# A post-norm decoder on one core: a divided preparation, and five elementwise steps on GpSimd in place of VectorE

## The chip, the core and the metric

The kernel runs on one core of a Trainium2 chip. The core has TensorE (matrix products), VectorE, ScalarE (functions by table), GpSimd, and SyncE, which here only issues DMAs. Each engine works through its own instructions in order, and engines wait for each other by semaphores. The metric is the device time of one execution in microseconds (us). Before the change its median over three runs was 1279.81 us (1278.04 to 1280.41).

## The reference

Two decoder layers of width 128 over 32 sequences of 128 tokens, all float32. Each of the six sublayers is followed by a layer norm, x = norm(x + f(x)), without scale or offset:

```python
# 1 selective state space: 16 states, 256 channels
xi = silu(conv4(x @ W_in[:, :256]) + conv_b); res = x @ W_in[:, 256:]
Bm, Cm = split(xi @ W_xproj, 2); delta = softplus(xi @ W_dt + b_dt); A = -exp(A_log)
h = h * exp(delta_t * A) + delta_t * B_t * u_t;  y_t = sum(h * C_t)   # u = xi, for each t
f1 = ((y + xi * D_param) * silu(res)) @ W_out
# 2 attention over a window of 16 context tokens, 16 heads of 8
# 3 eight experts, the best two by softmax(x @ gate_w.T), and a shared one
# 4 causal self-attention, one head:  softmax(Q K^T / sqrt(128)) V
# 5 masked cross-attention to ctx, then W_merge and b_merge
# 6 feed-forward 128-512-128 with rows rounded to 8 bits and weights to -1, 0, 1, gelu between
```

## The kernel before

**Tiling.** The 32 sequences are eight groups of four (NB = 4); a tile has 128 partitions and T = 512 columns, four sequences of 128, and twice that (HALVES = 2, 1024 columns) for the 256 channels of sublayer 1.

**Stages.** Each group goes through seven layers of code: `front` (convolution, B, C, delta), `scan`, `gates`, `keys`, `window` (output of sublayer 1, sublayer 2, the router), `experts` (sublayers 3 and 4) and `cross` (5 and 6). `run` (lines 96 to 116) overlaps the groups: in a full stage it works on front of group g + 4, scan of g + 3, window of g + 2, experts of g + 1 and cross of g. Eight stages hold a scan; front(0) alone goes ahead of them, and three stages without a scan follow the last.

**Order.** On each engine a layer is a Python generator that is cut at each `yield`. The table `SLOTS` (lines 44 to 78) gives each piece a place on its engine; `together` sorts by it. So each engine's order is written out by hand, and only semaphores order the engines among themselves.

**The scan.** For each of the 16 states n: ScalarE makes decay = exp(delta * A_n) (line 895), TensorE spreads row B_n over the partitions into PSUM (533), VectorE multiplies drive = du * B_n (1208), scans state (1219), and multiplies read = state * C_n (1232), C_n from PSUM (536). GpSimd adds read into y_sum (429). decay, state and read have two buffers each, so read n waits for add n - 2, and decay n + 1 for scan n - 1. The sum starts as xi * D_param, which ScalarE writes (903); that waits for the group before to have used y_sum in its output projection (570), and decay 1 stands behind it on ScalarE.

**The steps that move.** All on VectorE: `start_group` (1195 to 1201) copies the split of B and C and forms delta = sp_abs + sp_relu and du = delta * xi for the next group, after the last read. The window layer begins with y_sum * g_res (1242), the gating of y. `weigh` (1172 to 1180) sums the self-attention's row, inverts and multiplies (1179). The cross layer forms x5b = x5 + b2 (1410), used by the merge at 1434.

**The preparation.** SyncE issues 39 loads (298 to 325), then x, ctx and the mask. TensorE, ScalarE and VectorE wait for all 39 (450, 820, 1090). Then VectorE makes the convolution's weights, eight weights are transposed (454, 825), the ternary weights are formed from their mean (461 to 469, 1100 to 1117), output weights are centred (1122 to 1136), biases are split into three bf16 parts (1142 to 1156). Only then does front(0) begin.

Of the kernel before, what the change touches and what calls it, by code (L numbers as in the profile page):

```python
# [48 lines left out]
    "pe": {  # L49
        "keys": (0, 9),  # L50
        "cross": (1, 3, 19, 23, 28, 79, 84, 85, 89, 91, 102),
        "experts": (2, 6, 10, 11, 22, 31, 33, 38, 41, 54, 57, 68, 72, 76, 77, 80, 83, 88, 95, 98, 99, 100, 110, 111, 112),
        "window": (4, 7, 13, 20, 21, 24, 29, 30, 32, 34, 37, 39, 40, 46, 48, 50, 51, 52, 53, 55, 61, 62, 65, 66, 67, 69,
            70, 75, 78, 86, 87, 90, 92, 94, 97, 101),
        "scan": (5, 8, 12, 15, 16, 25, 26, 35, 36, 43, 44, 47, 49, 56, 58, 63, 64, 71, 73, 81, 82, 93, 96, 103, 104, 105,
            106, 107, 108, 109, 113, 114),
        "gates": (14, 17, 18),
        "front": (27, 42, 45, 59, 60, 74),
    },
    "act": {  # L60
        "cross": (0, 2, 9, 18, 21, 24, 30, 39, 60, 64, 65, 67, 68, 74, 76, 77, 79, 81, 84, 86, 89, 91, 98),
        "experts": (1, 6, 17, 28, 31, 43, 52, 57, 61, 69, 72, 78, 80, 82, 87, 97, 99, 100),
        "keys": (3, 13),
        "scan": (4, 7, 10, 11, 20, 22, 33, 34, 44, 50, 51, 63, 83, 88, 95, 96, 101),
        "window": (5, 8, 16, 19, 25, 26, 27, 29, 32, 35, 36, 37, 38, 40, 45, 46, 47, 48, 53, 55, 56, 59, 62, 66, 70, 71,
            75, 85, 90, 94),
        "gates": (12, 14, 15),
        "front": (23, 41, 42, 49, 54, 58, 73, 92, 93),
    },
    "dve": {  # L70
        "window": (0, 9, 18, 19, 25, 30, 32, 33, 39, 42, 43, 44, 49, 50, 55, 56, 68, 74, 77, 79, 81, 82, 86, 88, 90),
        "scan": (1, 2, 4, 5, 8, 10, 11, 12, 13, 14, 15, 20, 22, 23, 26, 29, 31, 35, 36, 37, 38, 40, 41, 45, 47, 48, 51,
            52, 53, 58, 63, 64, 70, 72, 76, 78, 84, 89, 91, 92, 93, 94, 95, 96, 97, 98, 99, 100, 104),
# [17 lines left out]
def unused(g, **where):  # L91

    return iter(())


def run(engine, slots, front, scan, gates, keys, window, experts, cross, begin=lambda: None):

    def at_once(**layers):
        begin()
        together(slots, layers)  # L100
# [18 lines left out]
def decoder(nc, x, ctx_in, mask, W_in, conv_w, conv_b, W_xproj, W_dt, b_dt, A_log, D_param, W_out,  # L119
            xWq, xbq, xWk, xbk, xWv, xbv, xWo, xbo, gate_w, up_w, up_b, down_w, down_b, sh_up_w, sh_up_b,  # L120
            sh_down_w, sh_down_b, aWq, abq, aWk, abk, aWv, abv, W_merge, b_merge, w1, b1, w2, b2, out):
    with ExitStack() as stack:
# [964 lines left out]
        def _(dve):  # L1087
# [94 lines left out]
            def front_layer(g, first=False, beside_cross=False):  # L1182
# [9 lines left out]
                if first:  # L1192
                    start_group(0)
# [276 lines left out]
```

## Time and profile before

| | us |
|---|---|
| median of three runs | 1279.81 |
| the profiled execution | 1277.91 |
| its span, first to last instruction | 1276.4 |
| VectorE busy in it | 1065.7 |
| GpSimd busy in it | 553.4 |

The stages, cut at the end of each one's last scan:

| stage | from to (us) | length | VectorE busy |
|---|---|---|---|
| preparation, front 0 | 0 to 66 | 66.0 | 19.5 |
| scan 0 | to 144.5 | 78.5 | 76.4 |
| scan 1, window 0 | to 260.1 | 115.6 | 104.4 |
| scan 2, experts 0 | to 386.4 | 126.3 | 112.2 |
| scan 3, cross 0 | to 518.2 | 131.8 | 127.9 |
| scan 4 (loop) | to 652.4 | 134.2 | 129.8 |
| scan 5 (loop) | to 787.9 | 135.5 | 129.7 |
| scan 6 (loop) | to 922.0 | 134.1 | 129.7 |
| scan 7 | to 1060.7 | 138.7 | 128.4 |
| window 7, experts 6, cross 5 | to 1174 | 113.3 | 60.7 |
| experts 7, cross 6 | to 1230 | 56.0 | 27.4 |
| cross 7 | to 1276.4 | 46.4 | 19.7 |

Times of rows are microseconds from the first instruction unless marked ns. "Idle" behind a row is the idle time of that engine just before it, with what ended it. L1219 is line 1219 of the kernel. Busy time counts neither waits nor the issue of DMAs.

### The profile page before, as it was taken

The page shows a single profiled execution, that of the slowest core. Times are in us where ns is not written, and L with a number is a line of the kernel's source. Part 1 is how long each engine was busy: PE and PEld are TensorE (multiplying, and loading weights), DVE is VectorE, ACT ScalarE, POOL GpSimd, SP SyncE. Part 2 cuts the span into 40 slices and gives each one's busy share as a digit, 9 for nine tenths or more (in the row PEclk, how much of TensorE's full clock was granted, in tenths as well). Part 3 has the DMA queues.
Part 4 walks back from the last instruction along what each step waited for, and adds up shares of the span by engine and source line. Part 5 has one row for each costly group of instructions (what it writes and reads, how often), then busy time and mean ns, then how long its engine had stood idle before and what let it go on. Part 6 is the DMA issues. An engine that isn't in the chain of part 4 may idle for free. (4 is left out here: it accounts for less than half of the span.)

```text
span 1276.4 us, 15811 instructions
## 1 busy us (share of the span) xinstructions
PE 888.7 (70%) x5648; PEld 425.1 (33%) x5662; DVE 1065.7 (83%) x1505; ACT 809.9 (63%) x1174; POOL 553.4 (43%) x207
## 2 busy tenths in 40 slices
PE   0645378368947995689658984897487867887652
PEld 0311133123423443344323442343233333434241
DVE  2489999788999999999999999999999885555544
ACT  0255266356856797588849874878586764766633
POOL 3058677346633662456244825374527424200000
PEclk9967599578978997799869975999697867988985
DMA  6000000000000000000000000000000000000000
GB/s 149 8 8 1 8 9 2 0 9 9 1 1 8 12 2 0 25 12 1 1 25 10 0 0 16 18 0 0 0 17 12 1 0 9 12 1 11 8 9 9
DMA packets 29289, 13.56 MB, mean 11 GB/s; under 512 B 7512, under 2 KB 28848, under 8 KB 29232
## 3 DMA queue, kind: packets, MB, share of 16 engines
q1 hardware_dynamic: 21840, 10.52, 3.1%
q10 hardware_dynamic: 7392, 2.29, 0.7%
q8 instruction: 34, 0.56, 0.2%
q14 instruction: 23, 0.19, 0.1%
HBM read 10.71 MB, written 2.10 MB: 10 GB/s over the span
## 5 line engine op out<-in xcount | busy, mean ns | idle before, releaser
L429 POOL TENSOR_TENSOR y_sum<-y_sum,read 128x1024 f32<-128x1024 f32 x128 | 466.8, 3647 | 438.5 <-DVE read L1232 437.4
L1219 DVE TENSOR_TENSOR_SCAN state<-decay,drive 128x1024 f32<-128x1024 f32 x128 | 309.0, 2414 | 2.0 <-issue 1.0
L895 ACT ACTIVATE decay<-delta,a_neg 128x1016 f32<-128x1016 f32 x128 | 144.2, 1137 | 68.3 <-DVE state L1219 42.9
L1208 DVE TENSOR_TENSOR drive<-du,b_ps 128x1024 f32<-128x1024 f32 x128 | 155.6, 1215 | 10.5 <-PE b_ps L533 7.9
L816 ACT ACT_TABLE_LOAD x122 | 156.5, 1283 | 2.9 <-PEq L1460 0.8
L1232 DVE TENSOR_TENSOR read<-state,c_ps 128x1024 f32<-128x1024 f32 x128 | 155.3, 1213 | 0.7
L536 PE MATMUL c_ps<-bc_split,sel 96*128 96x512 bf16 x128 | 60.5, 472 | 119.8 <-DVE read L1232 119.6
L438 POOL TENSOR_TENSOR k_heads<-kT,head_mask 128x1280 f32<-128x1280 f32 x32 | 76.6, 2392 | 118.5 <-ACT kT L918 75.7
L687 PE MATMUL two_ps<-x,w_up 128*128 128x512 f32 x128 | 75.0, 669 | 15.9 <-DVE ak L1334 15.9
L536 PEld LDWEIGHTS c_ps<-bc_split,sel 96*128 96x128 bf16 x128 | 13.3, 104 | 187.3 <-DVE read L1232 160.3
L1334 DVE TENSOR_TENSOR ak<-aq,two_ps 128x512 f32<-128x512 f32 x64 | 43.3, 677 | 34.7 <-PE two_ps L692 34.6
L533 PE MATMUL b_ps<-bc_split,sel 96*128 96x512 bf16 x128 | 58.9, 460 | 16.7 <-DVE bc_split L1197 13.1
L982 ACT ACTIVATE aq<-two_ps,up_col 128x512 f32<-128x512 f32 x64 | 44.0, 687 | 39.3 <-PE two_ps L687 39.0
L601 PE MATMUL win_ps<-k_heads,qT 64*32 64x512 f32 x512 | 68.9, 608 | 0.0
L493 PE MATMUL last_ps<-xT,w_conv 128*128 128x512 f32 x128 | 60.9, 621 | 0.7 <-ACT xT L843 0.7
L689 PE MATMUL two_ps<-ak,w_down 128*128 128x512 f32 x112 | 60.2, 621 | 0.0
L1266 DVE TENSOR_REDUCE top<-win_ps 128x8 f32<-128x512 f32 x64 | 43.5, 679 | 17.9 <-PE win_ps L601 17.9
L610 PE MATMUL win_ps<-ident,probs 128*128 128x128 f32 x256 | 41.9, 299 | 23.7 <-ACT probs L947 23.5
L951 ACT ACTIVATE pT<-win_ps 128x512 f32<-128x512 f32 x64 | 37.6, 596 | 28.5 <-PE win_ps L610 27.9
L947 ACT ACTIVATE probs<-probs 128x512 f32<-128x512 f32 x64 | 38.0, 625 | 13.3 <-DVE probs L1268 13.0
L1268 DVE TENSOR_TENSOR probs<-win_ps,top 128x512 f32<-128x512 f32 x64 | 44.3, 692 | 2.2
L610 PEld LDWEIGHTS win_ps<-ident,probs 128*128 128x128 f32 x256 | 31.6, 151 | 41.3 <-ACT probs L947 34.3
(316 smaller groups left out, 1794.8 us busy)
## 6 DMA issues: line engine op xcount, KB each, us to landing
x_in<-in_x SPq DMA_DIRECT2D x8, 256.0 KB, 2.8
ctx_win<-in_ctx SPq DMA_DIRECT2D x8, 256.0 KB, 2.8
out_x<-out_tok SPq DMA_DIRECT2D x8, 256.0 KB, 2.2
ctx_tok<-in_ctx ACTq DMA_DIRECT2D x7, 256.0 KB, 2.9
last_tiles<-in_L_attn_conv_w SPq DMA_DIRECT2D x1, 512.0 KB
w_up<-in_L_ffn_up_w SPq DMA_DIRECT2D x1, 512.0 KB
w_down<-in_L_ffn_down_w SPq DMA_DIRECT2D x1, 512.0 KB
last_tiles<-in_L_ffn_w SPq DMA_DIRECT2D x2, 256.0 KB
```

Of the source, the lines that this page charges most:

```text
L429: pool.tensor_tensor(y_sum[:], y_sum[:], read[:, n % 2], ALU.add).then_inc(sem("y_sum"), 1)
L438: pool.tensor_tensor(k_heads[:], kT[:, b].unsqueeze(1).broadcast_to([P, PAIRS, PAD + L]), head_mask[:].unsqueeze(2).broadcast_to([P, PAIRS ...
L493: mm = pe.matmul(bank[:], w_conv[:, k, h * P:(h + 1) * P], xT[:, :, k:k + L], start=(k == 0), stop=(k == TAPS - 1))
L536: pe.matmul(c_ps[:], sel[:, NS + n], bc_split[:], start=True, stop=True).then_inc(sem("c_ps"), 1)
L601: mm = pe.matmul(win_ps[u][QB * c:QB * c + QB, :], qT[rows_u, b * L + QB * c:b * L + QB * c + QB], k_heads[rows_u, :, QB * c:QB * c + KW], ...
L610: mm = pe.transpose(win_ps[u][:, i * P:(i + 1) * P], probs[:, 2 * pair:2 * pair + 2].rearrange("p h k -> p (h k)"), ident[:])
L687: pe.matmul(two_ps[1][:], w_up[:, i - 1], x2[:], start=True, stop=True).then_inc(sem("up_ps"), 1)
L816: act.preload_act_table_set(name)
L895: act.activation(decay[:, n % 2, :, 1:], delta[:].rearrange("p h (b t) -> p (h b) t", b=NB)[:, :, 1:], ACT.Exp, scale=a_neg[:, n:n + 1]).t ...
L1208: dve.tensor_tensor(drive[:], du[:], b_ps[:].unsqueeze(1).broadcast_to(both), ALU.mult).then_inc(sem("drive"), 1)
L1219: dve.tensor_tensor_scan(state[:, n % 2].rearrange("p h t -> p (h t)"), decay[:, n % 2].rearrange("p s t -> p (s t)"), drive[:].rearrange( ...
L1232: dve.tensor_tensor(read[:, n % 2], state[:, n % 2], c_ps[:].unsqueeze(1).broadcast_to(both), ALU.mult).then_inc(sem("read"), 1)
```

## The change

It has three parts. (1) The loads are divided into those of the first group (nine with x, on SyncE's and ScalarE's queues), those of the preparation and late ones; constants are made in the same order; the preparation becomes a layer `prep` of its own, which is interleaved with front(0). (2) delta, du, the gating, the self-attention's division and x5 + b2 are issued by GpSimd; what VectorE had by its own order becomes waits. (3) All `SLOTS` are new, and ScalarE's exp/ln table is loaded at the end of a stage in place of its beginning, and before the waits of two pieces of the cross layer. The core of the diff:

```diff
@@ SLOTS, of GpSimd
-        "scan": (0, 2, 4, 5, 6, 8, 9, 11, 12, 13, 14, 15, 16, 17, 18, 19),
-        "window": (1, 3, 7, 10),
+        "window": (0, 3, 6, 9, 14),
+        "scan": (1, 2, 4, 5, 7, 8, 10, 11, 12, 13, 15, 16, 19, 21, 23, 25),
+        "cross": (17, 18),
+        "front": (20, 22),
+        "experts": (24, 26),
...
@@ run
-    at_once(front=front(0, first=True))
+    at_once(front=front(0, first=True), prep=prep())
...
@@ loads
+        front_loads = [
+            (cw_row.rearrange("p c k -> p (c k)"), rows(conv_w.rearrange("c o k -> (c o k)"))),
+            (w_dt[:], W_dt.rearrange("(h p) n -> p h n", p=P)),
+        ]
+        front_loads_act = [
+            (w_xi, W_in[:, 0:DI]), (a_neg[:], rows(A_log)), (w_x[:], W_xproj.rearrange("(h p) n -> p h n", p=P)),
+            (cb_col[:], halves(conv_b)), (bdt_col[:], halves(b_dt)), (d_col[:], halves(D_param)),
+        ]
...
@@ GpSimd
+            def front_layer(g, first=False, beside_cross=False):
+                pool.wait_ge(sem("sp_ln"), g + 1)
+                if not first:
+                    pool.wait_ge(sem("decay"), g * NS)
+                pool.tensor_tensor(delta[:], sp_abs[:], sp_relu[:], ALU.add).then_inc(sem("delta"), 1)
+                yield
+                pool.wait_ge(sem("delta"), g + 1)
+                if not first:
+                    pool.wait_ge(sem("drive"), g * NS)
+                pool.tensor_tensor(du[:], delta[:], xi[:], ALU.mult).then_inc(sem("du"), 1)
...
             def window_layer(g, first=False):
+                pool.wait_ge(sem("y_sum"), g * NS + NS)
+                pool.wait_ge(sem("g_res"), g * HALVES + HALVES)
+                pool.tensor_tensor(y_sum[:], y_sum[:], g_res[:], ALU.mult).then_inc(sem("y_gated"), 1)
...
+            def experts_layer(g, first=False):
+                pool.wait_ge(sem("self_step"), g * 3 + 3)
+                pool.tensor_tensor(self_w[:], self_w[:], self_sum[:].unsqueeze(2).broadcast_to([P, NB, L]), ALU.mult
+                                   ).then_inc(sem("self_w"), 1)
...
+            def cross_layer(g, first=False, last=False, beside_gates=True, beside_front=True):
+                pool.wait_ge(sem("x5"), g + 1)
+                pool.tensor_tensor(x5b, x5, b2_row[:].unsqueeze(1).broadcast_to([P, NB, D]), ALU.add).then_inc(sem("x5b"), 1)
...
@@ ScalarE
+            for dst, src in front_loads_act:
+                act.dma_start(dst, src, allow_slow_non_contiguous=True).then_inc(sem("front_in"), 16)
+            for dst, src in prep_loads_act:
+                act.dma_start(dst, src, allow_slow_non_contiguous=True).then_inc(sem("weights_in"), 16)
             table(EXP_LN)
-            act.wait_ge(sem("weights_in"), LOADED)
-            act.wait_ge(sem("masks"), 1)
+            act.wait_ge(sem("front_in"), FRONT_LOADED)
+            act.wait_ge(sem("front_masks"), 1)
...
@@ VectorE
-            dve.wait_ge(sem("masks"), 1)
-            dve.wait_ge(sem("weights_in"), LOADED)
+            dve.wait_ge(sem("front_masks"), 1)
...
+            def prep_layer():
+                dve.wait_ge(sem("masks"), 1)
+                dve.wait_ge(sem("weights_in"), PREP_LOADED)
...
-                if first:
-                    start_group(0)
-
-            def start_group(g):
+                yield
                 dve.wait_ge(sem("bc_next"), g + 1)
+                if not first:
+                    dve.wait_ge(sem("c_ps"), g * NS)
                 dve.tensor_copy(bc_split[:], bc_next[:]).then_inc(sem("bc_split"), 1)
-                dve.wait_ge(sem("sp_ln"), g + 1)
-                dve.tensor_tensor(delta[:], sp_abs[:], sp_relu[:], ALU.add).then_inc(sem("delta"), 1)
-                dve.wait_ge(sem("delta"), g + 1)
-                dve.tensor_tensor(du[:], delta[:], xi[:], ALU.mult).then_inc(sem("du"), 1)
...
-                dve.tensor_tensor(x5b, x5, b2_row[:].unsqueeze(1).broadcast_to([P, NB, D]), ALU.add)
```

The new order of the full stage, read from the slots (A, S, D, R: add, scan, drive, read of step n). GpSimd: gating, A0, A1, heads 0, A2, A3, heads 1, A4, A5, heads 2, A6 to A9, heads 3, A10, A11, bias, A12, delta, A13, du, A14, division, A15 ("heads" is line 438, the keys by heads). VectorE at the end of the stage: R12, S13, three additions of b1 (1421), D14, attention of block 3, the fourth, R13, S14, the residual of sublayer 2, D15, the maximum of h (1425), R14, x2 (normalised), the router's logits and its two-best choice, the rounding of h, S15, the self-attention's shift, the router's weights, the self-attention's sum, R15, the split of B and C, the merge (1434) with its statistics, the residual of sublayer 4, the rounding rests, the output, x4; then D0, S0, D1, R0, S1. TensorE in the first stage: x transposed, convolution, B and C, the transposes of weights, the means, delta, then the rest of the preparation. ScalarE at the start of a full stage: ctx, y's start, decay 1, decay 2.

## Rows read from the trace of the kernel before

**Rows 1.** Page, part 1: busy us, share of the span, instructions of each engine.

```profile
PE 888.7 (70%) x5648; PEld 425.1 (33%) x5662; DVE 1065.7 (83%) x1505; ACT 809.9 (63%) x1174; POOL 553.4 (43%) x207
```

**Rows 2.** Stretches: length, then each engine's busy us, granted clock, DMA share, GB/s.

```profile
0.00:66.00 66.00, 19.88 (x54) 9.73 (x54) 19.52 (x60) 12.87 (x23) 11.21 (x47) 1.00 0.31 76
...
66.00:144.50 78.50, 35.61 (x70) 11.54 (x70) 76.44 (x53) 37.02 (x40) 62.01 (x15) 0.66 0.01 4
...
518.20:652.40 134.20, 104.09 (x703) 50.31 (x705) 129.77 (x182) 100.82 (x146) 66.03 (x21) 0.88 0.03 9
...
1060.70:1174.00 113.30, 92.77 (x665) 46.99 (x668) 60.68 (x154) 74.93 (x121) 13.81 (x6) 0.88 0.03 8
```

**Rows 3.** Timeline of VectorE, start: start us, us, instruction, idle time before it.

```profile
25.34 0.23 DVE L1091 CAST ident_b<-ident 128x128 bf16<-128x128 f32 x1 [25.34 <-DMA last_tiles<-in_L_ffn_w]
...
28.13 2.17 DVE L1097 TENSOR_TENSOR w_conv<-last_tiles 128x256 f32<-128x256 f32 x4
...
47.51 0.28 DVE L1156 CAST bias_split<-last_tiles 32x256 bf16<-32x256 f32 x1
...
67.70 1.23 DVE L1199 TENSOR_TENSOR delta<-sp_abs,sp_relu 128x1024 f32<-128x1024 f32 x1 [0.88 <-ACT sp_abs L873]
...
71.48 2.29 DVE L1219 TENSOR_TENSOR_SCAN state<-decay,drive 128x1024 f32<-128x1024 f32 x1
```

**Rows 4.** Timeline of TensorE and its weight loads, start to the first convolution.

```profile
31.96 0.29 PEld L454 LDWEIGHTS win_ps<-ident,last_tiles 128*128 128x128 f32 x2 [31.96 <-issue]
...
35.46 0.57 PE L462 MATMUL win_ps<-out_bias,mean_w 128*128 128x3 f32 x2
...
46.68 8.69 PE L493 MATMUL last_ps<-xT,w_conv 128*128 128x512 f32 x16 [0.75 <-ACT xT L843]
```

**Rows 5.** Timeline of SyncE's DMA queue: the first weight load and that of x.

```profile
0.83 0.39 SPq L325 DMA_DIRECT2D last_tiles<-in_L_attn_W_in  x1
...
19.96 0.43 SPq L340 DMA_DIRECT2D x_in<-in_x  x1
```

**Rows 6.** Stretches of 2 us during the loading of the weights.

```profile
2.00:4.00 2.00, 0.00 (x0) 0.00 (x0) 0.00 (x0) 0.11 (x1) 2.00 (x9) 1.00 0.93 282
...
10.00:12.00 2.00, 0.00 (x0) 0.00 (x0) 0.00 (x0) 0.00 (x0) 1.18 (x6) 1.00 0.25 49
```

**Rows 7.** Instructions of the add and the scan: ns min/median/max, first and last start.

```profile
L429 POOL TENSOR_TENSOR y_sum<-y_sum,read x128: 2342/4272/4304, 76.2 to 1063.0; 128x1024 f32<-128x1024 f32 x128
...
L1219 DVE TENSOR_TENSOR_SCAN state<-decay,drive x128: 2272/2284/4376, 71.5 to 1058.4; 128x1024 f32<-128x1024 f32 x128
```

**Rows 8.** Timeline of VectorE in a full stage of the loop.

```profile
525.09 1.23 DVE L1201 TENSOR_TENSOR du<-delta,xi 128x1024 f32<-128x1024 f32 x1
...
527.42 1.22 DVE L1242 TENSOR_TENSOR y_sum<-y_sum,g_res 128x1024 f32<-128x1024 f32 x1
...
528.55 1.21 DVE L1208 TENSOR_TENSOR drive<-du,b_ps 128x1024 f32<-128x1024 f32 x1
...
535.69 2.44 DVE L1169 TENSOR_TENSOR last_tiles<-last_tiles,cross_top 128x512 f32<-128x512 f32 x1
...
549.03 4.29 DVE L1219 TENSOR_TENSOR_SCAN state<-decay,drive 128x1024 f32<-128x1024 f32 x1
...
566.89 0.69 DVE L1410 TENSOR_TENSOR last_tiles<-last_tiles,b_row 128x512 f32<-128x512 f32 x1
...
634.69 0.69 DVE L1179 TENSOR_TENSOR self_w<-self_w,self_sum 128x512 f32<-128x512 f32 x1
```

**Rows 9.** Timeline of GpSimd in that stage: the add at the long scan.

```profile
548.81 2.36 POOL L429 TENSOR_TENSOR y_sum<-y_sum,read 128x1024 f32<-128x1024 f32 x1
```

**Rows 10.** Timeline of VectorE after the last scan: the router's maximum.

```profile
1144.26 0.19 DVE L1283 TENSOR_REDUCE lg_top<-win_ps 128x4 f32<-128x32 f32 x1 [1.15 <-PE win_ps L662]
```

**Rows 11.** Timeline of ScalarE in the full stage: y's start and decay 1.

```profile
532.40 1.33 ACT L903 ACTIVATE y_sum<-xi,d_col 128x512 f32<-128x512 f32 x2 [0.93 <-PE win_ps L572]
...
537.58 1.14 ACT L895 ACTIVATE decay<-delta,a_neg 128x1016 f32<-128x1016 f32 x1
```

More of the change, by code:

```diff
@@ L88, in together, with unused, run @@
         assert more == (left[name] > 0), name
-def unused(g, **where):
+def unused(*group, **where):
     return iter(())
-def run(engine, slots, front, scan, gates, keys, window, experts, cross, begin=lambda: None):
+def run(engine, slots, front, scan, gates, keys, window, experts, cross, prep, finish=lambda: None):
     def at_once(**layers):
-        begin()
         together(slots, layers)
-    at_once(front=front(0, first=True))
+        finish()
+    at_once(front=front(0, first=True), prep=prep())
     at_once(scan=scan(0, first=True), gates=gates(0, first=True), front=front(1))
@@ L314, in decoder @@
-        LOADED = 16 * len(loads)
+            (w_down[:], down_w.rearrange("e h d -> h e d")),
+        ]
+        late_loads = [
+            (w_res[:], W_in[:, DI:2 * DI]), (xbq_col[:], col(xbq)), (xbk_col[:], col(xbk)),
+            (abq_col[:], col(abq)), (abk_col[:], col(abk)), (shu_col[:], col(sh_up_b)), (sh_up[:], sh_up_w),
+            (w_up[:], up_w.rearrange("e d h -> d e h")), (b1_row[:], rows(b1)), (b2_row[:], rows(b2)),
+        ]
+        FRONT_LOADED = 16 * (len(front_loads) + len(front_loads_act))
@@ L364, in _ @@
             pool.memset(ident[:], 0.0)
+            pool.memset(sel_f[:], 0.0)
             pool.memset(mean_w[:], 1.0 / D)
+            pool.memset(one_col[:], 1.0)
+            pool.memset(eps_ln[:], EPS_LN)
+            pool.memset(xT[:], 0.0).then_inc(sem("const_step"), 1)
+            pool.wait_ge(sem("const_step"), 1)
+            pool.affine_select(out=ident[:], in_=ident[:], compare_op=ALU.not_equal, fill=1.0, base=0,
+                               pattern=[[-1, P]], channel_multiplier=1).then_inc(sem("const_step"), 1)
+            for part in range(3):
+                pool.wait_ge(sem("const_step"), 2 + part)
+                mm = pool.affine_select(out=sel_f[:], in_=sel_f[:], compare_op=ALU.not_equal, fill=1.0, base=-32 * part,
+                                        pattern=[[-1, 32]], channel_multiplier=1)
+                mm.then_inc(sem("const_step"), 1) if part < 2 else mm.then_inc(sem("front_masks"), 1)
+            pool.wait_ge(sem("front_masks"), 1)
+            pool.memset(decay[:], 0.0).then_inc(sem("front_masks"), 1)
             pool.memset(ones, 1.0)
-            pool.memset(sel_f[:], 0.0)
             pool.memset(band, 0.0)
@@ L1053, in cross_layer @@
                 yield
+                table(EXP_LN)
                 act.wait_ge(sem("ss1"), g + 1)
@@ L1229, in scan_layer @@
                     dve.wait_ge(sem("state"), g * NS + n + 1)
-                    if n >= 2:
+                    if n >= 2 or not first:
                         dve.wait_ge(sem("y_sum"), g * NS + n - 1)
```

340 lines of the change are left out of this document (177 added, 163 removed).

## The prediction, made before the changed kernel was run

> **What bounds the kernel now.** I read the busy times first, then the stages, the start, and last the two engines that the change shifts work between. VectorE is busy 83% of the span, more than any other engine [rows 1], but that is a mean over three regimes, which the table by stage separates [rows 2]. In the first 66 us VectorE works 19.5 us: nothing is scanned yet. From 66 us on every stage that holds a scan is VectorE's: 76.4 of 78.5 us in the first such stage and 129.8 of 134.2 in a full one of the loop. After the last scan it falls to 60.7 of 113.3 us, and there chains of short steps across engines set the time. So an instruction taken off VectorE pays in the middle, an earlier first scan pays in full, and at the end only what lies on the chain counts.
>
> The start, in order of time [rows 3, 4]: VectorE's first instruction waits until 25.34 us for the last weight load. 39 loads go out on SyncE's queue, one every 0.49 us, and that of x follows at 19.96 [rows 5]; with small loads in the queue the DMA engines were used only a quarter of the time [rows 6]. The weights' preparation then takes until 47.8 us, the first convolution starts at 46.68, the first scan at 71.48.
>
> In the middle VectorE and GpSimd hold each other up. GpSimd's add into y takes 2.34 us at its shortest and 4.27 at the median; a scan 2.28 at the median and 4.38 at most [rows 7]. The long scan at 549.03 (4.29 us) began 0.22 us after an add that took 2.36 us, and it ended 2.01 us late: it ran once the add had ended [rows 8, 9]. The subtraction at 535.69 lost 1.75 us of its 2.44 in the same way, against 0.69 for a step of its width [rows 8]. I read it as one resource that GpSimd and VectorE instructions with two SBUF inputs take in turn: whoever comes second waits for the whole of the other. Instructions with a PSUM input (drive, read, the shifts of the scores) run beside an add.
>
> **The change part by part.**
>
> *The divided preparation.* x and the nine loads that the first group needs go first, three on SyncE's queue and six on ScalarE's. At 0.49 us each the last of the six goes out at 3.8 us. They are 1.2 MB; at the 250 to 280 GB/s of a busy queue that is 4.5 us of transfer, so I put their landing at 7 to 8 us. VectorE then needs 2.6 us for the convolution's weights (2.17 us for the products at 28.13 [rows 3], and 0.4 for a copy behind them). ScalarE issues 17 loads, to 9.2 us, loads a table and copies x, near 11.3 us. First convolution: 12 us (estimate; 11 to 15) for 46.68. From there to the first scan it was 24.8 us [rows 3, 4]. Two things lengthen this. TensorE's order puts the transposes of the weights and the two means ahead of the delta matmuls: 31.96 to 36.03 us before [rows 4], so 4.1 us, 4.5 with the hand-over. And delta and du now come from GpSimd, at 2.35 us each (the shortest add of the same shape) for 1.23: 2.3 us more. VectorE's own 11.7 us of preparation (from the means at 36.03 to 47.8 [rows 3, 4]) lie beside that: they start when the means are there, 16 us after the convolution's start, and end about 30 after it, just as du does. So the first scan comes 31.6 us after the convolution, at 43.6 for 71.5: **27.9 us gained**, 24.5 to 30 with the bounds of 11 and 15 us and a little waiting. Cover: if VectorE's preparation runs late, every microsecond goes on this sum.
>
> *Five steps moved.* On VectorE delta took 1.23 us, du 1.23, the gating 1.22, the division and the bias 0.69 each [rows 3, 8]: 5.06 us per group. An instruction's record overlaps the next by about 0.09 us where nothing is waited for (the gating starts at 527.42, the next drive at 528.55), so from start to start the last three are worth 1.13, 0.6 and 0.6, and the group 4.8 us. If nothing replaced them, seven scan stages would give about 31 us: delta and du seven times, 2.46 each (17.2), the gating seven times (7.9), the division in five and the bias in four (5.5).
>
> On GpSimd each 1024-column step costs 2.35 to 4.3 us, free or behind a scan [rows 7]; a 512-column one is not in the trace: half of 2.35 at least, 2.35 at most, I take 1.3, as these instructions go by columns. That is 9.7 us more per group on an engine busy 66 of 134.2 us, so its total is no bound [rows 2]. Its place is: in two thirds of the steps an add runs in the 2.3 us of drive and read, right up to the next scan. Reading both orders of the full stage, delta falls beside three PSUM-fed additions of b1, du beside the maximum of h, the division and the gating beside the end of the stage; there windows of 5 us or more are free, and I cost the hold-ups at no more than before, when a subtraction and a scan lost 3.8 us in such a stage [rows 8].
>
> What comes late instead: normalising x2 now has nothing between it and the router's logits, which cost 1.15 us of idle time where this pair stood alone [rows 10], and the exponential behind it another 0.8; the residual of self-attention waits 0.3 us for a division that is slower and on another engine. Together 2.3 us of new waiting, of 4.8 saved: **2.5 us per full stage**, four of them, 10 us (bounds +0.5 and -7 us a stage, by the hold-ups of two more or two fewer 2 us steps).
>
> In the first scan stage VectorE and the shared resource are both full: delta and du put 4.7 us into gaps that have no room. The 2.5 us that VectorE is spared at the stage's end come back as held scans: 0. In the next two, the gating on GpSimd queues behind the last add; y's start, and behind it on ScalarE the decay of step 1 (at 532.40 and 537.58 in the loop [rows 11]), waits for it, and so does scan 1; I take 2 and 2.5 us gained of 3.6 and 4.2. The stage of the last scan loses no delta and du: 2.4. After it the gating no longer stands behind normalising x4 (1 us), the bias leaves the chain of the last groups (0.6 each for two), and the division adds 0.7: 1.5, within 3 either way.
>
> *Waits and order.* du and delta wait for the last drive and decay of the group before; behind them on GpSimd stand the adds of steps 13 and 14, and VectorE's read two steps later waits for those. The merge waits for the bias, which is done long before. Table loads of ScalarE move, two more in a full stage; ScalarE has 33 us idle there [rows 2]. The changed order of all slots is in the waits above.
>
> **Sum**, against the profiled execution's 1277.9 us (span 1276.4, 1.5 around it; it lies 1.9 under the median of the runs, 1279.8): 27.9 + 0 + 2 + 2.5 + 10 + 2.4 + 1.5 = 46.3. **1232 us**.
>
> **Rivals.**
>
> *All of it pays* (1200 to 1218). The 31 us are had, and some of the 2 us hold-ups go, since the new order leaves more room between an add and the next scan: 1277.9 - 27.9 - 31 = 1219, less a few of the holds. For it: VectorE is at 97% in the full stage. Against: the router's wait.
>
> *Only the start pays* (1244 to 1258, centre 1250). Delta, du and the gating each hold a scan or a normalisation for 2 us, as the add at 548.81 did [rows 9]: 6 us for 4.8. For it: 16 scans of 2.28 and 16 adds of 2.35 us alone take 74 of the 134 us. The Trainium skill (Perfetto Trace Analysis, Optimizing Scalar/DVE Operations) has this as a rule: GpSimd and VectorE share an SBUF read port, so that moving work between the two might not help. The trace bears out the sharing [rows 7 to 9]; whether the moves fall into gaps is what the order decides.
>
> *The start does not move as far* (1256 to 1275). ScalarE's 17 issues block behind full rings, or the first loads share the engines with the later ones, and the convolution starts at 25 us or later: half of the 28 us. Against: one queue took 39 loads at 0.49 us each on average [rows 5].
>
> *Slower* (1280 to 1300). GpSimd takes its work strictly in order, so that the division, which waits for VectorE's sum, holds the last add, that holds the gating, and that y's start, decay 1 and scan 1 of the next group. It decides against the change from 4.8 + 27.9 / 7 = 8.8 us of new idle time per group. My count has almost none: the gating ends some 5 us after the last read (the division's rest, 2.35 and 2.35). From the gating's end to y's start it took 3.8 us before (528.6 to 532.40 [rows 8, 11]), here some 6.7, since the projection stands on TensorE behind the sums for x4; with 1.33 us for y's start and 1.14 for the decay [rows 11] scan 1 may start at 14.2. VectorE comes to it after 8.6 us of the stage's tail and 6.0 us of drive, scan 0, drive and read, at 14.6. So 9 us would have to be missing in that chain.
>
> **Chances.** Forecast 55% (1218 to 1244), all of it 18%, only the start 16%, half the start 7%, slower 4%. The range 1207 to 1255 leaves out the outer part of the second case and the last two. A difference under 0.2%, some 2.5 us, can't be told from none: faster 0.95, same 0.01, slower 0.04.
>
> **What would show it.** The first convolution near 12 us and first scan near 43.6. VectorE's busy time lower by 8 x 5 = 40 us, GpSimd's higher by 75 or more. The loop's stage at 131 to 132 us with about 1 us of idle time before the router's maximum and its sum, and no more than two long scans or shifts per stage. Wrong would be: a first scan past 47 us; new idle time before scan 1 or before read; scans of 4.3 us at steps 13 to 15.

## The result

The changed kernel takes 1265.31 us at the median (1262.56 to 1265.49), the kernel before 1279.68 in the same runs: a ratio of 0.9882, 95% interval 0.9868 to 0.9895. It is faster, but by 14.4 us and not by the 46 forecast, and 1265.3 lies above the range (1207 to 1255). The profiled execution took 1262.56 us, its span 1260.8.

The page's first part after the change, against [rows 1]:

```profile
PE 911.6 (72%) x5654; PEld 432.3 (34%) x5662; DVE 1018.9 (81%) x1465; ACT 829.1 (66%) x1190; POOL 646.4 (51%) x247
```

VectorE is relieved of 46.8 us, more than the 40 forecast, and GpSimd has 93 more. The work moved as meant; the time did not follow. Three stages of the changed kernel, to set against [rows 2] (columns: length, busy time and instructions of each engine, granted clock, DMA): the first scan stage, the one behind it, and a full one.

```profile
47.50:124.50 77.00, 34.23 (x68) 11.22 (x68) 76.48 (x49) 38.58 (x39) 66.67 (x17) 0.66 0.01 4
124.50:246.00 121.50, 80.56 (x534) 33.23 (x534) 96.73 (x90) 60.61 (x79) 80.53 (x24) 0.70 0.02 5
510.20:644.80 134.60, 107.93 (x704) 51.70 (x703) 122.35 (x178) 102.82 (x148) 77.91 (x25) 0.87 0.03 9
```

In the full stage VectorE works 122.35 us for 129.8 before, in 134.6 us for 134.2: what it saved, it now waits. The table has every stage, cut at the ends of the last scans, in us of one profiled execution each; the three columns on the right are experiments told below.

| | before | after | forecast change | change | preparation alone | moves, old order | new order, no moves |
|---|---|---|---|---|---|---|---|
| start to first scan | 71.5 | 47.5 | -27.9 | -24.0 | 44.6 | 44.2 | 47.0 |
| scan stage 0 | 73.0 | 77.0 | 0 | +4.0 | 73.0 | 77.0 | 77.4 |
| stage 1 | 115.6 | 121.5 | -2 | +5.9 | 122.2 | 122.7 | 118.3 |
| stage 2 | 126.3 | 127.3 | -2.5 | +1.0 | 126.3 | 131.8 | 124.5 |
| stage 3 | 131.8 | 136.9 | -2.5 | +5.1 | 131.8 | 138.7 | 146.0 |
| stage 4 (loop) | 134.2 | 134.6 | -2.5 | +0.4 | 134.2 | 140.9 | 144.6 |
| stage 5 (loop) | 135.5 | 134.1 | -2.5 | -1.4 | 135.4 | 140.5 | 142.2 |
| stage 6 (loop) | 134.1 | 136.7 | -2.5 | +2.6 | 134.0 | 141.8 | 144.4 |
| stage 7, last scan | 138.7 | 130.3 | -2.4 | -8.4 | 139.0 | 139.5 | 133.7 |
| behind it | 215.7 | 214.9 | -1.5 | -0.8 | 215.4 | 215.2 | 223.5 |
| span | 1276.4 | 1260.8 | -46.3 | -15.6 | 1255.8 | 1292.3 | 1301.6 |

Where it went can be read in three places. At the start (timeline of TensorE, GpSimd and VectorE; columns: start, length, engine, line and operation):

```profile
12.18 10.10 PE L550 MATMUL last_ps<-xT,w_conv 128*128 128x512 f32 x16 [6.19 <-ACT xT L909]
41.23 1.02 DVE L1229 CAST bias_split<-last_tiles 96x256 bf16<-96x256 f32 x1
42.19 2.36 POOL L452 TENSOR_TENSOR du<-delta,xi 128x1024 f32<-128x1024 f32 x1
43.19 1.63 DVE L1234 TENSOR_TENSOR last_tiles<-last_tiles,bias_split 96x256 f32<-96x256 f32 x1
46.23 1.22 DVE L1279 TENSOR_TENSOR drive<-du,b_ps 128x1024 f32<-128x1024 f32 x1
47.49 2.29 DVE L1290 TENSOR_TENSOR_SCAN state<-decay,drive 128x1024 f32<-128x1024 f32 x1
```

The convolution starts at 12.18 us, as forecast. But du is done at 44.55, and the first drive begins at 46.23: VectorE is still splitting biases. Two of these steps were held: the cast, which ends 0.14 us after GpSimd's delta (39.77 to 42.11), and the subtraction at 43.19 beside du. In the preparation alone (experiment 1), with both on VectorE, they take 0.23 and 0.42 us. At the end of scan stage 0 (GpSimd and VectorE):

```profile
113.44 2.34 POOL L447 TENSOR_TENSOR delta<-sp_abs,sp_relu 128x1024 f32<-128x1024 f32 x1
120.04 2.34 POOL L452 TENSOR_TENSOR du<-delta,xi 128x1024 f32<-128x1024 f32 x1
...
113.63 4.30 DVE L1290 TENSOR_TENSOR_SCAN state<-decay,drive 128x1024 f32<-128x1024 f32 x1
120.23 4.30 DVE L1290 TENSOR_TENSOR_SCAN state<-decay,drive 128x1024 f32<-128x1024 f32 x1
```

Both moved steps begin 0.19 us ahead of a scan, which then takes 4.30 us for 2.28: twice 2.0 us, the stage's whole 4.0. And in the full stage (list of VectorE's waits; columns: total, times, longest):

```profile
DVE ak L1398 <- PE two_ps L749: 2.1, 2, 1.8
DVE lg_top L1347 <- PE win_ps L719: 2.0, 1, 2.0
DVE norm L1317 <- PE win_ps L675: 1.9, 1, 1.9
DVE top L1330 <- PE win_ps L658: 1.5, 2, 1.3
DVE last_tiles L1487 <- PE last_ps L846: 1.4, 1, 1.4
DVE resid_win L1335 <- PE win_ps L711: 0.6, 1, 0.6
```

Six readers of TensorE's results wait 9.5 us (the first line is hid_w, whose tile bears another name here). Before, the list of this stage held 2.0 us in all. Only the second line, the router's, was in the forecast, with 1.15 us.

### The profile page after: what moved, and what is told of

Read it like the earlier page. It is cut to its first block, busy times and chain, and to the rows that moved or that the text cites. A ratio compares the mean times of both kernels' runs of the same rounds, so it can differ in the third digit from the quotient of the medians.

```text
span 1260.8 us, 15888 instructions
## 1 busy us (share of the span) xinstructions
PE 911.6 (72%) x5654; PEld 432.3 (34%) x5662; DVE 1018.9 (81%) x1465; ACT 829.1 (66%) x1190; POOL 646.4 (51%) x247
## 4 chain that ended last, share of the span: by engine, by line
PE 38%; ACT 31%; DVE 18%; issue 9%; POOL 2%; ACTq 1%; another core or an unknown queue 0%; DVEq 0%; POOLq 0%
ACT L873 8%; ACT decay L962 5%; DVE state L1290 4%; PE win_ps L649 3%; DVE read L1303 3%; PE win_ps L667 3%; PE last_ps L564 3%; PE win_ps L658 2%; ACT L962 2%; PE last_ps L550 2%; PE two_ps L744 2%; ACT aq L1049 2%; DVE drive L1279 2%; POOL y_sum L463 2%; ACT hqT L1146 2%
## 5 line engine op out<-in xcount | busy, mean ns | idle before, releaser
L463 POOL TENSOR_TENSOR y_sum<-y_sum,read 128x1024 f32<-128x1024 f32 x128 | 480.3, 3753 | 214.9 <-DVE read L1303 212.7
L1290 DVE TENSOR_TENSOR_SCAN state<-decay,drive 128x1024 f32<-128x1024 f32 x128 | 302.7, 2365 | 0.6
L962 ACT ACTIVATE decay<-delta,a_neg 128x1016 f32<-128x1016 f32 x128 | 142.8, 1135 | 44.4 <-DVE state L1290 41.1
L667 PE MATMUL win_ps<-ident,probs 128*128 128x128 f32 x256 | 50.3, 341 | 55.3 <-ACT probs L1014 55.3
L744 PE MATMUL two_ps<-x,w_up 128*128 128x512 f32 x128 | 71.2, 638 | 5.8 <-DVE ak L1398 5.8
L481 POOL TENSOR_TENSOR self_w<-self_w,self_sum 128x512 f32<-128x512 f32 x8 | 8.3, 1041 | 129.1 <-DVE self_sum L1412 129.1
L667 PEld LDWEIGHTS win_ps<-ident,probs 128*128 128x128 f32 x256 | 36.0, 171 | 79.7 <-ACT probs L1014 77.5
L746 PE MATMUL two_ps<-ak,w_down 128*128 128x512 f32 x112 | 57.2, 592 | 0.0
L1007 ACT ACTIVATE v_blk<-win_ps 64x256 f32<-64x256 f32 x32 | 12.3, 385 | 58.1 <-PE win_ps L649 58.1
```

The costliest lines, as they stand in the source:

```text
L463: pool.tensor_tensor(y_sum[:], y_sum[:], read[:, n % 2], ALU.add).then_inc(sem("y_sum"), 1)
L667: mm = pe.transpose(win_ps[u][:, i * P:(i + 1) * P], probs[:, 2 * pair:2 * pair + 2].rearrange("p h k -> p (h k)"), ident[:])
L744: pe.matmul(two_ps[1][:], w_up[:, i - 1], x2[:], start=True, stop=True).then_inc(sem("up_ps"), 1)
L962: act.activation(decay[:, n % 2, :, 1:], delta[:].rearrange("p h (b t) -> p (h b) t", b=NB)[:, :, 1:], ACT.Exp, scale=a_neg[:, n:n + 1]).t ...
L1290: dve.tensor_tensor_scan(state[:, n % 2].rearrange("p h t -> p (h t)"), decay[:, n % 2].rearrange("p s t -> p (s t)"), drive[:].rearrange( ...
```

## The experiments

The edits are given shortened, partly in words. Three theories, which the expectations call A, B and C, stood against each other: the new order loses what the moves gave (A), the moves themselves give nothing (B), or chains through TensorE end last in any order (C).

**1. The preparation alone**: slots of the kernel before, with the new preparation's pieces set between those of `front` as in the change.

```diff
- pool: delta, du, gating, division, bias     (back on dve, at their old places)
- SLOTS of the change
+ SLOTS of before, "prep" between the pieces of "front"
```

> The divided preparation alone, with the order of all slots of the kernel before and all five steps on VectorE. Both theories agree here, and the run is the base for the others: the changed kernel's first scan stands 24.0 us earlier (47.5 for 71.5 us), and with delta and du of the first group back on VectorE it should come some 2 us earlier still, at about 45. If that is passed on in full: 1279.7 - 26 = 1254 us. If the first scan stages give part of it back, as they seem to in the changed kernel (+4.0 in the first one): 1258 to 1262. Above 1265 the preparation would be where the changed kernel lost.

1254.52 us (1248.38 to 1263.4), ratio 0.9809, 0.9753 to 0.9865. By the medians some 24 us are gained, so everything else in the change costs 1265.3 - 1254.5 = 10.8 us net. That size is rough: the interval of this ratio is 7 us to either side, and one of the four runs (1263.4) lies above the changed kernel's fastest. The first scan starts at 44.6. Stage 1 gives 6.6 back (122.2 for 115.6), and later stages stand as before. For that, the same stretch of work in this kernel and in the one before (windows; columns as above):

```profile
156.00:169.00 13.00, 12.91 (x75) 4.80 (x76) 7.87 (x10) 4.37 (x7) 8.75 (x3) 0.50 0.00 1
```

```profile
183.00:196.00 13.00, 13.00 (x65) 5.78 (x64) 11.80 (x12) 4.79 (x7) 10.35 (x4) 1.00 0.00 0
```

TensorE was granted its low level, 1.2 GHz, here and its high one, 2.4 GHz, there, and VectorE waits 4.8 us for one spread behind the convolution, which cost it 1.0 before. Ahead of the stretch TensorE had waited alike, 3.36 us for ScalarE here and 3.65 there; why the level differs was not tried. The runs of this kernel spread roughly with the mean granted clock: spans of 1246.6 us at 0.831, 1249.8 at 0.828, 1255.8 at 0.820 and 1261.6 at 0.821.

**2 and 3. The two halves of the rest.** Two: the moves in the old order. Three: the new order with all steps on VectorE.

```diff
# 2  SLOTS of before, GpSimd: gating, add 0 .. add 7, bias, .. add 11, division, add 12, delta, add 13, du, add 14, add 15
# 3  SLOTS of the change; dve: gating ahead of drive 0, delta and du behind read 14, division and bias at their inputs
```

> Divided preparation and all five moved steps, but the slots of the kernel before on TensorE, ScalarE and VectorE; on GpSimd the gating goes first, the bias after the add of step 7, the division after that of step 11, delta and du after those of steps 12 and 13. Theory A (the moves pay and the new order of the slots loses it again: some 8 us of new waits for TensorE's results in a full stage): clearly below the run with the preparation alone, by 15 to 20 us, about 1236. Theory B (the moves themselves give nothing, because GpSimd's steps hold VectorE's up, or because the gating and delta come later): no lower than the preparation alone, 1254 to 1262. Theory C (with VectorE relieved the chains through TensorE end last in any order): a few us below the preparation alone, about 1250, with new idle time before the same readers as in the changed kernel.

> Divided preparation and the changed kernel's order of slots on TensorE, ScalarE and VectorE, with all five steps on VectorE (the gating ahead of the first drive, delta and du behind the read of step 14, division and bias where their input is made). Theory A (the order loses): well above the run with the preparation alone, by 10 to 25 us, 1265 to 1280, with idle time of VectorE of some 8 us in a full stage. Theory B (the moves lose): at or below the preparation alone, about 1250 to 1255. Theory C (chains through TensorE): VectorE is busy 5 us more per stage and idle less, 1255 to 1265.

Two: 1293.72 us, ratio 1.011 (1.0083 to 1.0136), 39 us above the preparation alone. Three: 1302.05, ratio 1.0165 (1.0125 to 1.0206), 47.5 above it. So theories A and B both held, each in its own half, and both with a larger loss than forecast: the moves lose in the old order, and the order loses without the moves. Together they lose 10.8. A full stage of the preparation alone, of two and of three:

```profile
497.80:631.90 134.10, 104.37 (x705) 50.35 (x705) 129.68 (x181) 100.85 (x146) 65.99 (x21) 0.88 0.03 9
```

```profile
514.40:655.30 140.90, 106.92 (x706) 51.67 (x705) 132.52 (x177) 100.90 (x146) 77.65 (x26) 0.84 0.03 9
```

```profile
513.30:657.80 144.50, 109.14 (x708) 51.83 (x706) 130.08 (x182) 103.33 (x148) 69.09 (x20) 0.87 0.03 9
```

In two, VectorE lost 5.06 us of instructions and is busy 2.8 us more: the others run longer. That is less than half of the 6.8 us that the stage lost; the rest is idle time, 8.4 us for 4.4. In three it is busy as before and idle 14.4 us for 4.4. Its waits:

```profile
DVE ak L1388 <- PE two_ps L723: 3.8, 3, 3.2
DVE top L1320 <- PE win_ps L632: 2.1, 1, 2.1
DVE lg_top L1337 <- PE win_ps L693: 2.0, 1, 2.0
```

The same readers as in the changed kernel, with no step moved: the waits belong to the order.

**4, 6, 7, 8. One move at a time**, in the old order.

```diff
# 4  GpSimd: .. add 12, delta, add 13, du, add 14, add 15
# 6  GpSimd: .. add 14, add 15, delta, du
# 7  GpSimd: gating, add 0, ..
# 8  GpSimd: .. add 7, bias, .. add 11, division, ..
```

> Divided preparation, the order of the kernel before, and only delta and du on GpSimd, after the adds of steps 12 and 13. By my prices seven times 2.46 us leave VectorE: 17 us below the preparation alone if nothing comes in their place (theory A), about 1238; with a hold of 2 us for each of the two (theory B) 4 x 7 = 28 against 17, some 5 to 10 us above it; theory C: half of the gain or less, 1246 to 1254.

> As the run with only delta and du on GpSimd in the old order (1281.7 us), but both stand behind the stage's last add on GpSimd instead of between the adds of steps 12 to 15. If the 27 us that this move cost were scans and other steps of VectorE held by GpSimd (and reads held behind the waiting delta), they go: at the stage's end VectorE runs steps fed from PSUM, and the two take 4.7 us of its 8.6 us there. Then at or below the preparation alone: 1240 to 1255. If the move itself costs (du comes later than VectorE wants it wherever it stands): 1265 to 1285, with idle time ahead of the first drive.

> Divided preparation, the order of the kernel before, and only the gating of y on GpSimd. By my price eight times 1.13 us leave VectorE: 1246 us. If GpSimd's 2.35 us (for 1.22) put the next group's start of y and its scan 1 later, or hold the first scans: 1254 to 1262. All four moved steps together cost 39 us in this order and delta with du 27 of them, so gating, division and bias should share 12 us of loss if the costs add.

> Divided preparation, the order of the kernel before, and only the self-attention's division (behind the add of step 11 on GpSimd) and the bias of x5 (behind that of step 7). By my price 0.6 us each in five and four stages: 1249 us. If each holds a step of VectorE for its 1.0 to 1.3 us, or holds the adds and with them the reads while it waits for its input: 1254 to 1262.

Four: 1281.71 us; six: 1278.96; seven: 1266.69; eight: 1259.1 (1247.82 to 1260.33), which with its ratio of 0.9811 (0.9762 to 0.9859) can't be told from the preparation alone. 27, 12 and 5 us add up to 44, near two's 39. Six and eight lie within one of their forecasts (1265 to 1285, 1254 to 1262); four and seven lost more than any of theirs. In four, GpSimd and VectorE:

```profile
635.47 2.34 POOL L447 TENSOR_TENSOR delta<-sp_abs,sp_relu 128x1024 f32<-128x1024 f32 x1
642.06 2.34 POOL L452 TENSOR_TENSOR du<-delta,xi 128x1024 f32<-128x1024 f32 x1
...
635.75 4.20 DVE L1276 TENSOR_TENSOR_SCAN state<-decay,drive 128x1024 f32<-128x1024 f32 x1
642.35 4.21 DVE L1276 TENSOR_TENSOR_SCAN state<-decay,drive 128x1024 f32<-128x1024 f32 x1
```

In six they stand at the stage's end, where I had expected only PSUM-fed steps. There they hold the output's normalisation, four instructions that take 1.22 us together in the preparation alone and 5.44 here:

```profile
509.59 2.35 POOL L447 TENSOR_TENSOR delta<-sp_abs,sp_relu 128x1024 f32<-128x1024 f32 x1
512.02 2.35 POOL L452 TENSOR_TENSOR du<-delta,xi 128x1024 f32<-128x1024 f32 x1
...
509.26 5.44 DVE L1430 TENSOR_SCALAR out_tok<-last_tiles,mv,rs 128x128 f32<-128x128 f32 x4
```

In seven the gating holds the same normalisation by 2.0 us. So in the old order a 1024-column step saves VectorE 1.2 us and holds one of its instructions for about 2, at each place that was tried. That is not the whole loss. In stage 4 VectorE's busy time grew by 1.5 us in four, 1.9 in six and 0.9 in seven, and its idle time by 2.4, 0.8 and 1.9: in four 2.9 us ahead of one normalisation that waits for ScalarE, in seven 1.3 ahead of a drive. What sets this part was not isolated.

**9. Presence alone**: a GpSimd step that no one needs, where seven put the gating; the gating stays on VectorE.

```diff
+ pool.wait_ge(sem("y_sum"), g * NS + NS)
+ pool.tensor_tensor(beside[:], w_conv[:], w_conv[:], ALU.mult)      # 1024 columns
```

> The preparation alone, with one more GpSimd product of 1024 columns per group, of two inputs in SBUF and into a tile that nobody reads, ahead of the stage's first add, where the moved gating stood; the gating itself stays on VectorE, and the output is unchanged. It asks what the GpSimd instruction costs by its mere presence. Theory B as the traces now suggest it (a step moved to GpSimd saves VectorE 1.2 us and holds one VectorE step of two SBUF inputs for 2.0 us): eight times about 2.0, 1254.5 + 16 = 1270 us, with one more held step of VectorE in each stage. If the gating lost its 12 us by coming later, and not by holding VectorE: 1254 to 1257.

1268.32 us (1267.56 to 1268.99): 13.8 above the preparation alone, 1.7 per group. It is shorter than a step with float32 output, and the hold is shorter with it:

```profile
505.56 1.89 POOL L457 TENSOR_TENSOR beside<-w_conv 128x1024 bf16<-128x1024 f32 x1
...
505.12 2.94 DVE L1428 TENSOR_SCALAR out_tok<-last_tiles,mv,rs 128x128 f32<-128x128 f32 x4
```

Presence is thus the price of the hold. Seven spares VectorE 1.2 x 8 us that nine doesn't, holds it some 0.3 x 8 longer, and ended only 1.6 below it; so some 6 us go elsewhere, to the gating's later end as I read it, which was not isolated. Seven's runs spread from 1260.9 to 1273.5, so the 6 us are rough.

**5 and 10. Exchanging slots where the changed kernel waits.** Ten uses five's slots up to the loop's end, the changed kernel's own behind it.

```diff
- D5 hid_w1 top0 R4 S5       + D5 R4 hid_w1 top0 S5
- resid_two att2 D12 bc_mid quant1 bc_rest2    + resid_two bc_mid quant1 bc_rest2 att2 D12
- top6 top7 D13 x3 R12       + top6 D13 R12 top7 x3       (TensorE: c12 b13 ahead of var2)
- hpre1 hpre2 D14 att3 hpre3 R13    + hpre1 D14 R13 hpre2 att3 hpre3
- x2 logits gate quant2      + x2 quant2 logits gate      (ScalarE: likewise)
```

> The changed kernel with a few slots exchanged so that VectorE has other work at hand where it waited for TensorE in the full stage: read 4 ahead of the second hid_w (1.84 us of idle time there), the split of the first group's B and C and the quantisation of x5 ahead of the attention's division (1.92), drive 13 and read 12 ahead of the last maximum (1.31; on TensorE their spreads go ahead of the variance), drive 14 and read 13 ahead of the third addition of b1 (1.40), and the quantisation of h between x2 and the router's logits (1.97). Theory A (the order of the slots loses what the moves gave, and these waits are what it loses): 5 to 8 us less in each of some five stages, 1265 - 30 = 1235, at least below 1250. Theory C (the chains through TensorE end last whatever stands between): the waits move to the next reader and the time stays within 5 us of 1265.

> The run with the exchanged slots (1266.7 us) had its last scan's end 5.9 us earlier than the changed kernel and gave back 8.8 after it. Here the exchanged slots stand up to the loop's end, the changed kernel's own from the last scan stage on. If the exchanged slots gain what the stages show: 1265 - 6 = 1258, up to 1262. If the loss behind the last scan stood in for the gain (chains merely shifted): 1265.

Five: 1266.68 us (ratio 0.9902, 0.9884 to 0.9921). Ten: 1265.15 (1261.78 to 1269.12). Neither differs from the changed kernel, as theory C forecast for five; ten's gain of 6 us did not come. Five's full stage:

```profile
505.20:638.90 133.70, 104.69 (x704) 49.88 (x705) 124.41 (x177) 103.34 (x149) 73.86 (x25) 0.91 0.03 9
```

Of the five targeted waits, 8.9 us, 2.1 are left, and idle time fell from 12.25 to 9.3 us, but VectorE is busy 2.1 us longer: where it no longer waits, it is held, most in a normalisation (1.07 us) and a cast (0.87).

**11. The first two groups' delta and du back on VectorE**, in the changed kernel.

```diff
+ if first: make_delta(0)                       # behind bc_split
+ if first and n == NS - 2: make_delta(1)       # behind read 14
```

> The changed kernel with delta and du of the first two groups back on VectorE: at the start, and behind the read of step 14 of the first scan stage. The first scan stage lasted 77.0 us in the changed kernel with two scans held for 2 us each, and 73.0 without one held with the preparation alone. If delta and du on GpSimd hold those two scans: back to 73 + 2.5 for the two steps on VectorE, and a first scan at about 45 for 47.5: 1265 - 4 = 1261 us. If the holds come from GpSimd's adds as such: 79.5 and no gain, 1265 or more.

1259.88 us (1258.27 to 1264.88), ratio 0.9863 (0.9829 to 0.9896): 5.4 us below the changed kernel, near the 4 expected, though the intervals overlap. Of this the start gave 3.2 (first scan at 44.3 for 47.5). No scan is held any more in scan stage 0, yet it lasts 77.4 us, not 75.5, because now GpSimd's add holds du:

```profile
116.24 3.25 DVE L1285 TENSOR_TENSOR du<-delta,xi 128x1024 f32<-128x1024 f32 x1
```

**12. A version from the parts**: the preparation alone to the loop's end, from the last scan stage on the changed kernel's order and moves.

```diff
+ slots = SLOTS_LAST                            # in run, ahead of the stage of scan(G - 1)
+ if moved(g, G - 2): gating on pool            # likewise division from G - 3, bias from G - 4
```

> The preparation alone (old order, all on VectorE) up to the loop's end; from the last scan stage on the changed kernel's order with gating, division and bias on GpSimd. That stage took 130.3 us in the changed kernel for 139.0 with the preparation alone, and what follows it 215 in both. If these 8.7 us belong to the stage's order: 1254.5 - 8.7 = 1246 us. If they depend on what the stage before leaves behind: 1250 to 1256.

1251.94 us (1250.61 to 1262.86), ratio 0.9825, 0.9786 to 0.9864: the lowest median of all, though the preparation alone lies within its interval, and the 1246 us of the first expectation were not reached. In the profile the last scan stage took 128.3 us for 139.0 and the part behind it 219.9 for 215.4.

**13 and 14. Stage 1's long wait.** In the changed kernel, TensorE and VectorE:

```profile
133.50 3.78 PE L627 MATMUL win_ps<-y_sum,w_out 128*128 128x512 f32 x4 [5.59 <-POOL y_sum L468]
138.24 0.38 PE L590 MATMUL b_ps<-bc_split,sel 96*128 96x512 bf16 x1
...
138.73 1.22 DVE L1279 TENSOR_TENSOR drive<-du,b_ps 128x1024 f32<-128x1024 f32 x1 [7.42 <-PE b_ps L590]
```

The spread for drive 1 is queued on TensorE behind the output projection, which waits for GpSimd's gating. Thirteen changes that queue, fourteen does so on top of eleven.

```diff
- pe:  wout, b1, c1, b2        + pe:  b1, c1, b2, wout
- act: y_start, decay 1, 2     + act: decay 1, 2, y_start
```

> The changed kernel with the spreads for drives 1 and 2 and read 1 ahead of the output projection on TensorE, and decays 1 and 2 ahead of y's start on ScalarE. In the changed kernel's second stage drive 1 stood 7.4 us behind that projection, which waited for GpSimd's gating, and in the third stage drives waited 5.6 us. If that queue is the cause of the miss of those two stages: 6 to 12 us off them, 1265 - 9 = 1256. In the full stages no such wait was there, and nothing should change. If the wait only moves on to read 2, which needs the first add and so y's start: 1262 to 1266.

> The same, with delta and du of the first two groups on VectorE besides (that alone: 1259.9 us). If the two gains add: 1259.9 - 9 = 1251. If both take out the same wait: 1256 to 1260.

Thirteen: 1290.85 us, ratio 1.0092 (1.0072 to 1.0113); fourteen: 1293.42. Stage 1 did become shorter, 118.5 us for 121.5, but stages 3 to 7 lost 34 us: there the projection now stands behind a spread that waits for read 0, y's start and the projection's square follow late on ScalarE, and the spread for drive 3 is queued behind their variance (TensorE and VectorE in stage 4):

```profile
530.06 0.61 PE L594 MATMUL c_ps<-bc_split,sel 96*128 96x512 bf16 x1 [4.52 <-DVE read L1308]
...
539.78 1.10 PE L500 MATMUL win_ps<-squares_scan,mean_w 128*128 128x512 f32 x2 [2.74 <-ACT resid_scan L997]
...
541.47 1.22 DVE L1284 TENSOR_TENSOR drive<-du,b_ps 128x1024 f32<-128x1024 f32 x1 [4.59 <-PE b_ps L591]
```

My expectation that the full stages would not change fell, and with it both forecasts of fourteen (1251, 1256 to 1260).

**15 and 16. TensorE's work or latency?** Three of the convolution's four taps are left out, in the changed kernel and in the preparation alone as the control.

```diff
- for k in range(TAPS):
+ for k in (TAPS - 1,):
```

> The changed kernel with three of the convolution's four taps left out (the output is not the reference's): 6 matmuls of 512 columns less on TensorE, 5.5 us of 108 in a full stage at the high clock, about twice that at the low one. If the waits of its full stage (12.3 us idle) are TensorE's work queued ahead of what VectorE wants, 3 to 5 us of them go in each stage: 1265 - 30 = 1235, and less in the control. If they are latency from engine to engine (maximum, exponential, transposes, products, division): 1258 to 1265, with the same waits.

> The control: the preparation alone with the same three taps left out (the output is not the reference's). VectorE is idle 4.4 us in its full stage, of which TensorE's results end little, so the loop should not change; the start loses some 4 us of convolution, and the second stage, which waits 4.8 us for a spread behind the convolution at the low clock, may lose up to 5: 1254.5 - 4 to 1254.5 - 10 = 1245 to 1250.

Fifteen: 1261.08 us (1257.74 to 1263.32), sixteen 1252.23 (1251.36 to 1258.76, for 1245 to 1250 forecast): 4.2 and 2.3 less, the second within the spread. In the changed kernel that came from the start alone (first scan at 41.1 for 47.5 us, scan stage 0 at 77.0 as before); the full stages got no shorter (137.8, 135.0 and 136.5 for 134.6, 134.1 and 136.7). The control's loop stages got some 2 us longer (136.0 for 134.2). Fifteen's waits:

```profile
DVE ak L1398 <- PE two_ps L749: 4.9, 2, 4.7
DVE lg_top L1347 <- PE win_ps L719: 2.0, 1, 2.0
DVE norm L1317 <- PE win_ps L675: 1.5, 1, 1.5
```

So the waits do not simply follow the amount of TensorE's work ahead of them. With less of it the granted clock also fell (mean 0.808 for 0.828, and 0.802 for 0.82 in the control), which may hide a gain, so latency across the engines is the reading that remains, and not shown by itself.

## Why the prediction was wrong

By its own steps:

- **The start**, 27.9 forecast, 24.0 measured. The convolution came when said. From there to the first scan it took 35.3 us for 31.6: I had VectorE's preparation end "just as du does", and it ended 1.7 us later, with two of its steps held by delta and du for 2.0 us together. And the convolution took 10.10 us for 8.69 [rows 4], at the same granted clock of 1.00; in the preparation alone it took 8.53, and why it was longer here is open. The cover named there failed as described, and the sign for it, a first scan past 47 us, appeared.
- **Scan stage 0**, 0 forecast, +4.0 measured. The step saw that the gaps were full and let the holds cost the 2.5 us that VectorE is spared. They cost 4.0, in the scans of steps 14 and 15, and what is spared lies behind the last scan, in the next stage.
- **Stages 1 and 2**, 4.5 gained by forecast, 6.9 lost, with the cause shown in part. I named the chain by the gating, for y's start and decay 1, and left out TensorE's queue: the spread for drive 1 stands behind the projection (7.42 us of waiting in stage 1, 3.25 in stage 2). In stage 2 the projection waited for a ScalarE copy behind a step of the router's weights, 0.69 us elsewhere, that the gating (251.24 to 253.65) held (VectorE and TensorE):

```profile
251.47 2.71 DVE L1391 TENSOR_TENSOR att<-attT,qT 96x512 f32<-96x512 f32 x1
254.99 3.75 PE L627 MATMUL win_ps<-y_sum,w_out 128*128 128x512 f32 x4 [3.25 <-ACT comb_split L1040]
```

But taking the spread out of that queue gave back only 3.0 of stage 1's 5.9 us (thirteen), and the preparation alone, with the gating on VectorE, loses 6.6 there. The rival of the in-order GpSimd, to which I gave 4% for the loop, is not what happens: no division stands ahead of the gating in these two stages, and scan 1 follows read 0 without a wait.
- **The four full stages**, 10 gained by forecast, 6.7 lost: the largest miss. The sentence that failed is "The changed order of all slots is in the waits above", with 2.3 us of new waiting. VectorE's idle time rose by 7.8 us in stage 4 (12.25 for 4.43), and five of the six waits listed above were not in my count. The saving of 4.8 was right, and the holds were even fewer than assumed: instructions lasting over 0.6 us too long sum to 0.9 us for 3.8 before. Busy time fell by 7.4 us and waiting took all of it. With no step moved, the new order alone has 14.4 us of idle time there (experiment 3). Stage 3 lost most, 5.1 us; its idle time rose from 3.9 to 18.6, and the longest wait is the residual of self-attention behind the moved division, to which I gave 0.3 us; it waited 0.8 before and 2.4 in the new order without moves (timeline of VectorE):

```profile
383.57 0.75 DVE L1415 SCALAR_TENSOR_TENSOR resid_two<-two_ps,out_bias,x 128x512 f32<-128x512 f32 x1 [3.58 <-PE two_ps L784]
```

- **The last scan stage** gained 8.4 for 2.4, **what follows** 0.8 for 1.5.

By its number the result lies in the range of "The start does not move as far" (1256 to 1275), but by chance: the convolution came at 12.18 us, not at 25. By its mechanism "Only the start pays" (1244 to 1258) was nearest, and half of that is shown: in the old order a moved 1024-column step holds VectorE for 2 us and saves 1.2, so the moves by themselves lose, with idle time on top. The Trainium skill's rule that moving work between GpSimd and VectorE might not help (Perfetto Trace Analysis, Optimizing Scalar/DVE Operations) agrees with experiments 4, 6 and 7, where it costs 27, 24 and 12 us. What that rival lacked is the second half: the changed kernel's order removes the holds, and pays for it in waits (experiment 3). I treated order and moves as one edit with one price list; on top of the preparation each alone costs 39 and 48 us, the pair 11.

Open stay the latency of each wait in the new order, the idle time that the moves add in the old one, and why TensorE's clock stood low in stage 1 with the early start.

## What to carry to other kernels

Where two engines take turns at one resource, price a moved step at its full length on the slower engine, as a hold of whatever the other one wants next, and not at the time it saves; nine's needless step measures that price directly. Here it was a lower bound, as idle time came on top. When a change rewrites a static order, its waits can't be read from the old trace at the pairs that one happens to notice: walk the whole new order for each reader of another engine's result, and widen the range by what the old order's slack was hiding. Measure the divided parts singly: here one of them alone was better than the whole, by the medians.

## What the runs showed of the hardware that I had not expected

I had read the shared resource as one for VectorE instructions with two SBUF inputs. The output's normalisation has one tile and two scalars per partition, and was held as fully: 2.0 us by the gating in seven, 4.2 us by delta and du in six. In five a cast with one input took 1.29 us for 0.42; it ended 0.29 us after a GpSimd add that ran from 592.70 to 596.98:

```profile
595.98 1.29 DVE L1266 CAST bc_mid<-resid_scan 96x512 bf16<-96x512 f32 x1
```

The Trainium skill (SBUF — State Buffer, Who interferes with whom) has VectorE's modes with two ports among the holders and lets whoever issues first keep the pair for a whole instruction. These holds agree with that. And GpSimd's 1024-column product took 1.89 us with bf16 output for 2.35 with float32, so its length is not set by the columns alone; that product also had one tile as both inputs, and which of the two matters was not tried.
